# Moving the subtraction for the low half of an RNN state from VectorE to GpSimd

## The diff under test

The subtraction moves, with its wait for the f32 state, to GpSimd's queue, directly ahead of the addition into X of the same layer and step. The addition's own wait for the same state is dropped, as it now stands behind that of the subtraction.

```diff
         @block.gpsimd
         def _(pool):
+            def rnn_low(l, t):
+                pool.wait_ge(rnn_h[l], t + 1)
+                nc.gpsimd.tensor_tensor(hid16[l][:, :, 1], hid[l][:, t % 2], hid16[l][:, :, 0], ALU.subtract).then_inc(rnn_lo[l], 1)
+
             def add_hidden(l, t):
 
-                pool.wait_ge(rnn_h[l], t + 1)
                 if l == 0 and t == 0:
...
                 for l, t in layers(slot):
+                    rnn_low(l, t)
                     add_hidden(l, t)
...
-            def rnn_low(l, t):
-                after(nc.vector.tensor_tensor(hid16[l][:, :, 1], hid[l][:, t % 2], hid16[l][:, :, 0], ALU.subtract),
-                      rnn_h[l], t + 1).then_inc(rnn_lo[l], 1)
...
                     add_lstm(t)
-                for l, s in layers(slot):
-                    rnn_low(l, s)
                 for name, c, i in due(slot, "dve"):
```

## The program it belongs to

```python
def rnn(x, h0, Wx, Wh, b):            # layers 0 and 3
    step: h = tanh(h @ Wh + (x_t @ Wx + b))
def lstm(x, h0, Wx, Wh, b):           # layer 2
    step: i, f, o = sigmoid(...); g = tanh(...)
          c = f * c + i * g;  h = o * tanh(c)
def attention(x, ax, ...):            # layer 1: 16 heads of 64
    # each position attends to the relay token, and to its neighbours before, at, behind it

x = x + rnn(x, cond, L0...)
x = x + attention(x, cond, L1...)
x = x + lstm(x, cond, L2...)
x = x + rnn(x, cond, L3...)
```

## Where the time went without the edit

| | |
|---|---|
| time, median of 3 | 285.46 us (284.62 to 285.84) |
| profiled execution, span of the slowest core | 283.7 us (cores: 281.3 to 283.7) |
| busy, whole span | PE 83%, DVE 69%, ACT 63%, POOL 17% |
| 40 to 100 us, busy of 60 us | PE 49.1, DVE 54.1, ACT 37.3, POOL 11.1 |
| 100 to 220 us, busy of 120 us | PE 106.4, DVE 95.0, ACT 84.6, POOL 20.7 |
| 220 to 283 us, busy of 63 us | PE 50.2, DVE 27.2, ACT 39.4, POOL 6.1 |
| chain that ended last | PE 48%, DVE 21%, issue 13%, ACT 12% |

### Its profile

How to read it: one execution, slowest core, us unless ns; L and a number is a source line. 1 busy time by engine, 2 the same in 40 slices (tenths; PEclk the granted TensorE clock), 3 DMA queues, 4 the chain that set the end, 5 groups by cost and what they waited for, 6 DMA issues and landing times.

```text
span 283.7 us, 14567 instructions; the slowest of 8 cores (281.3 to 283.7 us)
## 1 busy us (share of the span) xinstructions
PE 235.6 (83%) x5469; PEld 206.8 (73%) x5469; DVE 196.2 (69%) x788; ACT 178.9 (63%) x776; POOL 47.4 (17%) x143
## 2 busy tenths in 40 slices
PE   4777899886578978899988899998678998777774
PEld 4766766565466878889868888897678897777773
DVE  1546678999978878688777788778878534444442
ACT  2255567864447778677868866576475678565663
POOL 1023324141100133241102221000000000010001
PEclk9999999999988999799999999999999999999998
DMA  5993860220200110022000002300000000000000
GB/s 132 302 335 138 264 256 12 68 81 7 68 1 2 27 56 5 3 74 76 12 2 21 7 5 69 90 6 2 22 2 7 2 5 3 25 2 5 5 18 7
DMA packets 6510, 15.79 MB, mean 56 GB/s; under 512 B 1304, under 2 KB 2712, under 8 KB 5672
## 3 DMA queue, kind: packets, MB, share of 16 engines
q1 hardware_dynamic: 6296, 14.75, 16.5%
q10 hardware_dynamic: 144, 0.11, 0.2%
HBM read 10.07 MB, written 0.52 MB: 37 GB/s over the span
## 4 chain that ended last, share of the span: by engine, by line
PE 48%; DVE 21%; issue 13%; ACT 12%; DMA 3%; DVEq 1%; SPq 1%; ACTq 0%; POOLq 0%
PE ps_gfi L1381 16%; PE ps_rnn L1341 10%; PE ps_k L1278 6%; DMA stage_a<-wk_in 3%; ACT tanh_cell L769 3%; DVE cell_gates L1068 3%; ACT cell_gates L759 3%; DVE terms L1066 3%; PE ps_og L1381 2%; ACT hid_rnn L741 2%; DVE prod L1116 2%; PE ps_q L1278 2%; DVE score L1121 2%; DVE mix L1151 2%; PE ps_q L1311 2%
## 5 line engine op out<-in xcount | busy, mean ns | idle before, releaser
L618 POOL TENSOR_TENSOR X<-X,hid_rnn 128x16 f32<-128x16 f32 x128 | 39.5, 309 | 223.8 <-ACT hid_rnn L743 223.1
L1341 PE MATMUL ps_rnn<-hid_rnn,r_hi 128*128 128x40 f16 (+1 forms) x1008 | 49.3, 188 | 2.1 <-DVE hid_rnn L1060 2.0
L741 ACT ACTIVATE hid_rnn<-ps_rnn,tanh_scale 128x16 f16<-128x16 f32 x127 | 33.7, 266 | 23.5 <-PE ps_rnn L1341 22.8
L1381 PE MATMUL ps_gfi<-h_lstm,wh_hi 128*128 128x40 f16 x1512 | 48.1, 179 | 0.0
L1381 PE MATMUL ps_gfi<-h_lstm,wh_lo 128*128 128x40 f16 x756 | 29.5, 180 | 22.2 <-DVE h_lstm L1075 18.4
L1381 PEld LDWEIGHTS ps_gfi<-h_lstm,wh_lo 128*128 128x128 f16 x756 | 23.6, 96 | 31.3 <-DVE h_lstm L1075 26.0
L1381 PEld LDWEIGHTS ps_gfi<-h_lstm,wh_hi 128*128 128x128 f16 x1512 | 42.7, 96 | 0.1
L759 ACT ACTIVATE cell_gates<-ps_gfi,tanh_scale 128x48 f32<-128x48 f32 x64 | 19.2, 300 | 36.5 <-PE ps_gfi L1381 35.9
L1341 PE MATMUL ps_rnn<-hid_rnn,r_lo 128*128 128x40 f16 (+1 forms) x504 | 34.5, 188 | 8.2 <-ACT hid_rnn L741 5.9
L1341 PEld LDWEIGHTS ps_rnn<-hid_rnn,r_hi 128*128 128x128 f16 x1008 | 38.3, 100 | 3.1 <-DVE hid_rnn L1060 2.8
L1060 DVE TENSOR_TENSOR hid_rnn<-hid_rnn 128x16 f16<-128x16 f32 x128 | 23.5, 184 | 18.3 <-ACT hid_rnn L743 17.7
(11 more groups left out here) (181 smaller groups left out, 527.1 us busy)
## 6 DMA issues: line engine op xcount, KB each, us to landing
key_here<-key_next SPq DMA_DIRECT2D x8, 240.0 KB
key_before<-key_next SPq DMA_DIRECT2D x8, 224.0 KB
stage_a<-wk_in SPq DMA_DIRECT2D x1, 1024.0 KB, 9.9
stage_b<-wq_in SPq DMA_DIRECT2D x1, 1024.0 KB, 12.9
stage_c<-wv_in SPq DMA_DIRECT2D x1, 1024.0 KB, 16.1
key_next<-lstm_x_in SPq DMA_DIRECT2D x1, 1024.0 KB, 18.3
stage_a<-wo_in SPq DMA_DIRECT2D x1, 1024.0 KB, 7.0
stage_b<-lstm_h_in SPq DMA_DIRECT2D x1, 1024.0 KB, 6.6
```

What stands on the lines that cost most here:

```text
L618: nc.gpsimd.tensor_tensor(xs, xs, hid[l][:, t % 2], ALU.add).then_inc(x_done[l], 1)
L741: after(nc.scalar.activation(hid16[l][:, :, 0], ps, ACT.Tanh, scale=tanh_scale[:, l:l + 1]), ready, n).then_inc(rnn_hi[l], 1)
L1341: last = nc.tensor.matmul(to[:, m], w[:, k, m * P:(m + 1) * P], spread(state[:, k], to.shape[2]), start=start and m == 0 and k == 0, stop= ...
L1381: last = nc.tensor.matmul(to[:, i], w[:, k, half, cc * P:(cc + 1) * P], spread(state[:, k], WIDE), start=start and i == 0 and k == 0, stop ...
```

## Forecast, written ahead of the run

In-order queues taking turns were taken as the bound: VectorE to 100 us, TensorE and VectorE to 220, then the LSTM recurrence. 285.5 less 4 us gain plus 0.5 given back made 282.0 us, range 277 to 288.

## Timing with the edit

Change in run time: +0.88%.

The changed kernel is slower: 288.4 us (median of 8 runs, 287.3 to 289.3) against 285.8 us, a ratio of 1.0088 with a 95% interval of 1.0061 to 1.0115. The forecast was 282.0 us, with a range of 277 to 288.

A forecast was written before the change was run, and what follows sets the result against it.

The forecast's parts named there:

- GpSimd's delay: Low half of each state: GpSimd's later start and slower subtraction, mostly hidden behind the step's products; 0.5 us given back.
- the later start in hand (0.2 us): Subtraction after the tanh: GpSimd starts 0.20 us behind it, where VectorE starts 0.03 us behind.
- Beside a VectorE operation over two SBUF operands: GpSimd's subtraction, started beside such an operation: 0.75 us, against 0.22 us otherwise.
- A gain of 0.06 us in each of 42 pipeline steps: Slots before 220 us: mix and LSTM terms start earlier without the subtraction, many slots held by other engines; 2.5 us gained.
- A gain of 1.5 us: VectorE-bound stretch, 40 to 100 us, where VectorE's attention backlog sets the LSTM's start: 1.5 us gained over roughly 14 steps.
- Behind 220 us: About the last 22 slots: the LSTM recurrence sets the pace and VectorE has slack, so the change is worth nothing.
- The way to the other side: All 64 slots: low half queues on GpSimd, TensorE and LSTM wait, 0.15 us each less gains, about 290 us; slower 0.25.

The follow-up runs named there:

- later part: Against the kernel before, only subtractions from slot 42 on (both RNNs) moved to GpSimd, RNN 0's steps 0 to 41 left on VectorE: 284.11 us, ratio 0.9943.
- earlier part: Against the kernel before, only the subtractions of RNN 0's steps 0 to 41 moved to GpSimd, all from slot 42 on left on VectorE: 288.90 us, ratio 1.0108.

## Looking back

### Why the prediction was wrong

The main cause: on GpSimd the subtraction, which makes the low half of a state, lies on RNN 0's own recurrence, and there it costs 5.3 us between step 4 and step 40 (the traces' mean over the cores goes from 0.28 us early to 4.99 us late), for which the prediction had set 0.5 us. Of the 5.3 us, 2.4 are one subtraction that was held up beside a busy VectorE, and the rest is a loss of about 0.09 us in each step. The rest of the kernel wins back some 3.3 us, and the measured time ends 0.9% above the kernel before.

- **GpSimd's delay was said to be mostly hidden, since the low half is only needed for the last third of a step's products. This step failed.** The only step that the prediction looked at in time was one of the late pipeline, where LSTM products stand between a state and its use. Until the LSTM starts, behind RNN 0's step 41, the recurrence runs with nothing but itself: tanh, subtraction, products, tanh. There the low half was ready 0.21 us behind the tanh on VectorE and 0.36 us behind it on GpSimd, and a step took 1.26 to 1.27 us where it mostly took 1.17. With only steps 0 to 11 put back on VectorE, steps 12 to 40 still lost 2.4 us, 0.09 us each. The prediction had the later start in hand (0.2 us) and did not ask whether it was hidden in this stretch.
- **Beside a VectorE operation over two SBUF operands an operation of GpSimd was said to take 0.75 us. True as read, and not the worst case.** One subtraction, of RNN 0's step 8, took 2.4 us on seven cores and 3.4 us on the eighth, while VectorE ran several operations back to back. In the kernel before, VectorE stood still for each state to subtract it itself; the change took away that pause, VectorE went ahead with its weight conversions, and GpSimd's small subtraction did not come through. With GpSimd still subtracting, but VectorE made to wait for it in the first 12 steps, the hold vanished and the kernel took 285.96 us instead of 288.4, a ratio of 1.0008 to the kernel before. The Trainium skill, "SBUF — State Buffer", section "SBUF: two separate sides", calls the port pair of these two engines an exclusive lock, held by whoever starts first for the whole instruction. The blocking agrees; its length does not fit one instruction, as the longest VectorE operation in that stretch takes 0.68 us.
- **A gain of 0.06 us in each of 42 pipeline steps, 2.5 us, was expected where the recurrences run together. The gain is real, but smaller and not spread like that.** With only this later part moved the kernel took 284.11 us against 285.57 us for the kernel before, a ratio of 0.9943. The traces show 1.8 us of gain between the LSTM's start and its last step. It comes in the LSTM's first ten steps (1.7 to 1.8 us on the five cores whose clock was alike there); in the fifty behind, the lead moves to and fro and ends where it was, to 0.2 us. VectorE's earlier arrival became in part waiting: on core 5, its wait for the gates in front of `terms`, its first operation of an LSTM step, went from 24.6 us over the whole kernel to 33.3 with the full change and 32.9 with the later part alone, and stayed at 24.8 with the earlier part alone.
- **A gain of 1.5 us was expected in the VectorE-bound stretch before that; the LSTM started 3.8 us late instead.** Between RNN 0's step 40 and the LSTM's start 1.2 us are won back. Part of that is probably TensorE's clock, which was granted at 0.93 on all eight cores there before and at 1.00 on four of them after: these four win back 1.5 to 2.2 us, the others 0.4 to 1.6. Whether the rest is relieved VectorE or slack that absorbs a late RNN 0, no run told apart. The prediction counted roughly 14 steps in this stretch; it holds 22, steps 20 to 41 between 40 and 94 us.
- **Behind 220 us nothing was expected, and nothing shows:** the kernel was 1.7 us late at the LSTM's step 40 (219.2 us) and 1.7 us late at its last.
- **The way to the other side was named rightly in kind,** TensorE standing in its order in front of the products of the weights' high half with the state's low half, with 290 us. Its price was spread over 64 slots; in fact one step takes 2.4 us and the other steps up to 40 take nearly all the rest. That 290 us lies near the measured 288.4 is therefore in part luck.

The two halves, run alone, give -0.6% and +1.1%. Their sum of 0.5% is less than the 0.9% of both together, and within what the intervals allow.

### What to carry to other kernels

Ask of a moved operation not whether its new engine is idle, but on which recurrence its result lies in each stage of the kernel: the same subtraction is a gain where three recurrences interleave and a loss where one runs alone (-0.6% and +1.1% here), so choose the engine by stage. And look at what the old engine does with the time that it is given: a wait in its queue may have been what let the other engine's small operations through. A mean of 277 ns hid an instance of 2.4 us (3.4 us on another core), so look at the maximum of a line, too.

### What the runs showed of the hardware

A 128x16 subtraction on GpSimd, 0.22 us when undisturbed, was held for 2.4 and 3.4 us beside an unbroken run of VectorE operations on SBUF (subtractions of 0.68 us, casts and a scaling of 0.41 us each), and ended 0.08 us behind the last of them. It did not get in between them. Elsewhere it did: on core 5 of the kernel that moves only the later part, a subtraction that starts inside one 0.7 us operation is out while the next one runs:

```profile
118.58 0.71 DVE L536 TENSOR_TENSOR att<-relay_weight,relay_d 128x512 f32<-128x512 f32 x1
...
119.21 0.70 DVE L1160 TENSOR_TENSOR mix<-alpha,key_next 128x512 f32<-128x512 f32 x1
...
119.33 0.66 POOL L615 TENSOR_TENSOR hid_rnn<-hid_rnn 128x16 f16<-128x16 f32 x1
...
119.84 0.70 DVE L1160 TENSOR_TENSOR mix<-alpha,key_here 128x512 f32<-128x512 f32 x1
```

It ends at 119.99, behind the `mix` that ends at 119.91 and inside the one that began at 119.84. What decides whether GpSimd comes in between two VectorE operations (their kind, a wait between them, or the moment) was not tried.
